# A graph network on one core: the opening's loads, edge products and one-hots in another order

### Which function is being tuned?

```python
h = relu(layernorm(x))                           # 128 x 768
nodes = h @ Wn.T + bn                            # the node projection
edge_proj = edge_attr_256 @ We.T + be            # 2048 x 768
for l in range(3):
    msgs = nodes[src] + nodes[dst] + edge_proj
    agg = segment_sum(msgs, dst)
    t = relu(layernorm(concat([nodes, agg]) @ W1[l].T + b1[l]) * ln_g[l] + ln_b[l])
    nodes = t @ W2[l].T + b2[l] + nodes
# then self-attention over the nodes (8 heads of 96, Wqkv, Wo), added to nodes and x,
# and a second network with 12 heads of 64 (attention over the edges, on layernorm(x)), added to x
```

### What was edited?

SyncE issues the loads in another order: the first edge piece is split in two, x comes behind both, the first weight group is loaded in two halves, and the small constants move from ScalarE's queue to SyncE's, ahead of `we`. The bias split and its nine transfers move from VectorE and SyncE to GpSimd. The one-hots are made by one broadcast comparison for each piece instead of one for each tile, and the source one-hots come before the statistics of x. On TensorE the first warming run is 34 products instead of 42, 20 more stand behind the fourth edge tile, and tiles 8 to 15 stand between the first passes of the node projection; the turned counts come later. ScalarE rounds the destination one-hots before the standard deviation and the first weights before the relu.

```diff
@@ -20,7 +20,8 @@
 HC = C // 2
 HF = D // 2
 ET = E // 128
-EF_LOADS = (0, 4, 8, 12, ET)
+EF_LOADS = (0, 2, 4, 8, 12, ET)
+EF_PARTS = len(EF_LOADS) - 1
 NH0, DH0 = 8, 96
 NH1, DH1 = 12, 64
 QG = HF // DH0
@@ -28,7 +29,7 @@
 NG = NH1 // ZG
 Z_BANKS, T_BANKS = (6, 7, 0), (4, 5, 6)
 EPS = 1e-5
-WARM, REST = 42, 24
+WARM, REST = 34, 24
 SCALE = DH0 ** -0.5
 SLOPE = 0.2
 MASKED = -1e30
@@ -195,7 +196,8 @@
         in_x, in_idx, in_we, in_wo, in_small, in_bias = map(
             sem, ["in_x", "in_idx", "in_we", "in_wo", "in_small", "in_bias"])
         in_brow = [sem(f"in_brow{i}") for i in range(3)]
-        in_ef = [sem(f"in_ef{i}") for i in range(4)]
+        in_ef = [sem(f"in_ef{i}") for i in range(EF_PARTS)]
+        in_first = sem("in_first")
         in_slot = [sem(f"in_slot{i}") for i in range(SLOTS)]
         hi_ready, lo_ready, job_used = sem("hi_ready"), sem("lo_ready"), sem("job_used")
         pool_step = sem("pool_step")
@@ -263,25 +265,21 @@
                     sp.wait_ge(lo_ready, 2 * (g - SLOTS) + 2)
                 sp.dma_start(ring[:, g % SLOTS, :, :], wstream[g]).then_inc(in_slot[g % SLOTS], 16)
 
-            sp.dma_start(idx_sb[:], idx).then_inc(in_idx, 16)
-            for i in range(4):
+            def load_edges(i):
                 es = slice(EF_LOADS[i], EF_LOADS[i + 1])
                 sp.dma_start(ef_sb[:, es, :], ef[:, es, :]).then_inc(in_ef[i], 16)
-                if i == 0:
-                    sp.dma_start(x_sb[:], x).then_inc(in_x, 16)
-                if i == 2:
-                    load(0)
-            for g in range(1, G_N):
-                load(g)
-            sp.wait_ge(bias_split, 1)
-            sp.wait_ge(brow_zero, 1)
-            r = 0
-            for i, rows in enumerate(((L + 1) * C, (L + 1) * C, L * C)):
-
-                for p in range(3):
-                    sp.dma_start(brow[32 * i + p:32 * i + p + 1, 0:rows * 128].rearrange("o (r n) -> o r n", n=128),
-                                 bias_p[r:r + rows, p, :]).then_inc(in_brow[i], 16)
-                r += rows
+
+            sp.dma_start(idx_sb[:], idx).then_inc(in_idx, 16)
+            load_edges(0)
+            load_edges(1)
+            sp.dma_start(x_sb[:], x).then_inc(in_x, 16)
+            load_edges(2)
+            sp.dma_start(ring[:, 0, 0:JU, :], wstream[0][:, 0:JU, :]).then_inc(in_first, 16)
+            sp.dma_start(ring[:, 0, JU:GU, :], wstream[0][:, JU:GU, :]).then_inc(in_slot[0], 16)
+            load_edges(3)
+            load_edges(4)
+            load(1)
+            sp.dma_start(small[:], small_in).then_inc(in_small, 16)
             sp.dma_start(we_sb[:], we).then_inc(in_we, 16)
             for g in range(G_N, GROUPS):
                 load(g)
@@ -317,6 +315,24 @@
                 nc.gpsimd.affine_select(out=sel[:], in_=sel[:], compare_op=ALU.not_equal, fill=1.0, base=-32 * part,
                                         pattern=[[-1, 2 * NH1]], channel_multiplier=1).then_inc(sel_ready, 1)
 
+            pool.wait_ge(in_bias, 16)
+            nc.gpsimd.tensor_copy(bias_p[:, 0, :], bias_sb[:]).then_inc(bias_split, 1)
+            pool.wait_ge(bias_split, 1)
+            nc.gpsimd.tensor_tensor(bias_r[:, 0, :], bias_sb[:], bias_p[:, 0, :], ALU.subtract).then_inc(bias_split, 1)
+            pool.wait_ge(bias_split, 2)
+            nc.gpsimd.tensor_copy(bias_p[:, 1, :], bias_r[:, 0, :]).then_inc(bias_split, 1)
+            pool.wait_ge(bias_split, 3)
+            nc.gpsimd.tensor_tensor(bias_p[:, 2, :], bias_r[:, 0, :], bias_p[:, 1, :], ALU.subtract).then_inc(bias_split, 1)
+            pool.wait_ge(bias_split, 4)
+            pool.wait_ge(in_ef[2], 16)
+            pool.wait_ge(brow_zero, 1)
+            r = 0
+            for i, rows in enumerate(((L + 1) * C, (L + 1) * C, L * C)):
+
+                for p in range(3):
+                    pool.dma_start(brow[32 * i + p:32 * i + p + 1, 0:rows * 128].rearrange("o (r n) -> o r n", n=128),
+                                   bias_p[r:r + rows, p, :]).then_inc(in_brow[i], 16)
+                r += rows
             pool.wait_ge(lo_ready, JOBS)
             nc.gpsimd.memset(ft[:, :, DH1:DH1 + 1], 1.0).then_inc(ft_ones, 1)
 
@@ -425,13 +441,17 @@
                                 stop=part == 1)
 
                 passes_hi(0, 0)
+                if ver == 0:
+                    edge_features(range(ET // 2, ET - 4))
                 passes_hi(1, 0)
+                if ver == 0:
+                    edge_features(range(ET - 4, ET)).then_inc(ef_psum, 1)
+                passes_lo(0, 0)
+                passes_lo(1, 0)
+                passes_hi(0, 1)
                 if ver == 0:
                     turn_counts()
                     nodes_shift(0)
-                passes_lo(0, 0)
-                passes_lo(1, 0)
-                passes_hi(0, 1)
                 passes_lo(0, 1)
                 if ver == 0:
                     edges_product()
@@ -488,16 +508,15 @@
                 products(bank, j, [aggT_hi[:, k, :] for k in ks], [aggT_lo[:, k, :] for k in ks],
                          (agg_lo_ready, 2 * l + part + 1), stop=part == 1)
 
-            edge_features(range(0, ET // 2))
-            pe.wait_ge(consts, 3)
-            xhat_turn(0)
-            edge_features(range(ET // 2, ET - 4))
-
+            edge_features(range(0, 4))
+            keep_warm(5, 20)
+            edge_features(range(4, ET // 2))
             pe.wait_ge(onehot_b, 2)
             for j in range(ET):
                 mm = pe.matmul(banks[6][:, 0:128], oh_srcb[:, j, :], oh_dstb[:, j, :], start=j == 0, stop=j == ET - 1)
             mm.then_inc(count_psum, 1)
-            edge_features(range(ET - 4, ET)).then_inc(ef_psum, 1)
+            pe.wait_ge(consts, 3)
+            xhat_turn(0)
             nodes_product(0, 0)
 
             for l in range(L):
@@ -705,7 +724,6 @@
         @block.scalar
         def _(act):
             act.dma_start(bias_sb[:], biases).then_inc(in_bias, 16)
-            act.dma_start(small[:], small_in).then_inc(in_small, 16)
 
             def std_of(n):
                 act.wait_ge(stats_ready, n + 1)
@@ -759,17 +777,22 @@
             act.wait_ge(consts, 3)
 
             nc.scalar.activation(spare[:], eps[:], ACT.Sqrt)
-            act.wait_ge(onehot_f, 4)
+            act.wait_ge(onehot_f, EF_PARTS)
+            nc.scalar.copy(oh_dstb[:], oh_dst[:]).then_inc(onehot_b, 1)
             std_of(0)
-            nc.scalar.copy(oh_dstb[:], oh_dst[:]).then_inc(onehot_b, 1)
-            turned_relus(0)
-            high(0)
+            act.wait_ge(in_first, 16)
+            nc.scalar.copy(w_hi[:, 0, :, :], ring[:, 0, 0:JU, :]).then_inc(hi_ready, 1)
+            turned_relu(0, 0, None, hT_hi, hT_hi_ready)
             high(1)
+            turned_relu(0, 0, None, hT, hT_ready)
+            turned_relu(0, 1, None, hT, hT_ready)
+            act.wait_ge(hT_ready, C)
+            nc.scalar.copy(hT_hi[:, HC:C, :], hT[:, HC:C, :]).then_inc(hT_hi_ready, HC)
+            high(2)
             act.wait_ge(ef_psum, 1)
             for k in range(2):
                 ins = nc.scalar.copy(ef_sumT[:, k, :], banks[k][:, 0:128])
             ins.then_inc(ef_ready, 1)
-            high(2)
             high(3)
             high(J_N)
             nodesT_high(0, 0)
@@ -908,23 +931,18 @@
 
             V.memset(pick[:], 0.0).then_inc(pick_ready, 1)
             V.memset(brow[:], 0.0).then_inc(brow_zero, 1)
-            dve.wait_ge(pick_ready, 1)
-            for i in range(3):
-                V.memset(pick[32 * i:32 * i + 3, i, :], 1.0).then_inc(pick_ready, 1)
             dve.wait_ge(in_idx, 16)
             dve.wait_ge(consts, 3)
             link(V.tensor_copy(idxf[:], idx_sb[:]))
-            for j in range(ET):
-                ins = V.tensor_scalar(oh_dst[:, j, :], iota[:], idxf[:, 1, j:j + 1], None, ALU.is_equal)
-                if j + 1 in EF_LOADS:
-                    ins.then_inc(onehot_f, 1)
-
-
-            dve.wait_ge(in_bias, 16)
-            link(V.tensor_copy(bias_p[:, 0, :], bias_sb[:]))
-            link(V.tensor_tensor(bias_r[:, 0, :], bias_sb[:], bias_p[:, 0, :], ALU.subtract))
-            link(V.tensor_copy(bias_p[:, 1, :], bias_r[:, 0, :]))
-            V.tensor_tensor(bias_p[:, 2, :], bias_r[:, 0, :], bias_p[:, 1, :], ALU.subtract).then_inc(bias_split, 1)
+            def one_hot(dst, side, js):
+                n = js.stop - js.start
+                return V.tensor_tensor(dst[:, js, :], iota[:].unsqueeze(1).to_broadcast([128, n, 128]),
+                                       idxf[:, side, js].unsqueeze(2).to_broadcast([128, n, 128]), ALU.is_equal)
+
+            for i in range(EF_PARTS):
+                one_hot(oh_dst, 1, slice(EF_LOADS[i], EF_LOADS[i + 1])).then_inc(onehot_f, 1)
+            one_hot(oh_srcb, 0, slice(0, ET)).then_inc(onehot_b, 1)
+
 
             def stats_half(half, src):
                 return V.bn_stats(stats[:, half, :], src)
@@ -945,9 +963,10 @@
             link(stats_half(1, x_sb[:, HF:D]))
             aggregate_stats()
```

(7 more changed lines are left out.)

### What did one profiled run look like?

How to read it: one execution, slowest core, us unless ns; L and a number is a source line. 1 busy time by engine, 2 the same in 40 slices (tenths; PEclk the granted TensorE clock), 3 DMA queues, 4 the chain that set the end, 5 groups by cost and what they waited for, 6 DMA issues and landing times.

```text
span 160.2 us, 2710 instructions
## 1 busy us (share of the span) xinstructions
PE 149.0 (93%) x1017; PEld 138.5 (86%) x1017; DVE 136.5 (85%) x230; ACT 109.3 (68%) x183; POOL 5.1 (3%) x22
## 2 busy tenths in 40 slices
PE   6599999999979999979999979999999999979990
PEld 6599999998959999959999959999999979956780
DVE  6983997999979999888999978997969997474974
ACT  3057813987596799778598769498596997147860
POOL 6000000000000000000000000000000000000023
PEclk9959999999999999999999999999999999999997
DMA  4999999999999999967778970049900000000002
GB/s 91 335 422 408 269 404 426 428 418 423 426 421 423 416 423 398 375 282 251 290 248 313 347 324 5 2 110 264 207 12 0 2 4 0 0 0 4 0 0 98
DMA packets 5826, 37.13 MB, mean 232 GB/s; under 512 B 1044, under 2 KB 1622, under 8 KB 2390
## 3 DMA queue, kind: packets, MB, share of 16 engines
q1 hardware_dynamic: 5593, 36.77, 61.8%
q10 hardware_dynamic: 221, 0.20, 0.5%
HBM read 36.52 MB, written 0.39 MB: 230 GB/s over the span
## 4 chain that ended last, share of the span: by engine, by line
PE 82%; DVE 9%; DMA 4%; ACT 2%; issue 1%; SPq 0%; DVEq 0%
PE bank L359 17%; PE bank L356 17%; PE bank L365 17%; PE bank L403 6%; DMA shared<-ef 4%; DVE xhat L940 3%; PE bank L481 3%; PE bank L386 2%; PE bank L589 2%; PE bank L593 2%; PE bank L585 2%; PE bank L346 2%; PE bank L392 2%; DVE stats L930 1%; PE bank L691 1%; PE bank L552 1%
## 5 line engine op out<-in xcount | busy, mean ns | idle before, releaser
L985 DVE TENSOR_TENSOR w_lo<-ring,w_hi 128x1152 fp32r<-128x1152 f32 x52 | 68.8, 1351 | 1.9 <-ACT w_hi L756 1.8
L756 ACT CAST w_hi<-ring 128x1152 fp32r<-128x1152 f32 x52 | 58.7, 1158 | 8.1 <-PE bank L365 4.4
L356 PE MATMUL bank<-w_hi,aggT_hi 128*128 128x384 f32 x84 | 19.9, 344 | 0.0
L359 PE MATMUL bank<-w_lo,aggT_hi 128*128 128x384 f32 x84 | 19.3, 338 | 0.0
L365 PE MATMUL bank<-w_hi,aggT_lo 128*128 128x384 f32 x84 | 19.0, 341 | 0.0
L356 PE MATMUL bank<-w_hi,nodesT_hi 128*128 128x384 f32 x72 | 18.0, 358 | 0.0
L359 PE MATMUL bank<-w_lo,nodesT_hi 128*128 128x384 f32 x72 | 16.5, 337 | 0.0
L365 PE MATMUL bank<-w_hi,nodesT_lo 128*128 128x384 f32 x72 | 16.4, 335 | 0.0
L359 PEld LDWEIGHTS bank<-w_lo,aggT_hi 128*128 128x128 f32 x84 | 14.9, 188 | 0.4 <-DVE w_lo L985 0.4
L356 PEld LDWEIGHTS bank<-w_hi,aggT_hi 128*128 128x128 f32 x84 | 14.7, 188 | 0.5 <-ACT aggT_hi L722 0.5
L365 PEld LDWEIGHTS bank<-w_hi,aggT_lo 128*128 128x128 f32 x84 | 14.7, 188 | 0.1
(11 more groups left out here) (153 smaller groups left out, 224.1 us busy)
## 6 DMA issues: line engine op xcount, KB each, us to landing
ring<-wstream SPq DMA_DIRECT2D x26, 1152.0 KB, 10.2
ring<-wo SPq DMA_DIRECT2D x1, 2304.0 KB, 13.2
shared<-ef SPq DMA_DIRECT2D x4, 512.0 KB, 7.7
we_sb<-we SPq DMA_DIRECT2D x1, 768.0 KB, 6.3
x_sb<-x SPq DMA_DIRECT2D x1, 384.0 KB, 6.4
out<-ring SPq DMA_DIRECT2D x3, 128.0 KB, 1.7
small<-small_in ACTq DMA_DIRECT2D x1, 161.0 KB, 5.8
brow<-bias_p SPq DMA_DIRECT2D x6, 6.0 KB
```

Of the source, the lines that this page charges most:

```text
L356: pe.matmul(bank[:, 0:HF], his[i], w_hi[:, js, i, :], start=start and i == 0, stop=False)
L359: pe.matmul(bank[:, 0:HF], his[i], w_lo[:, js, i, :], start=False, stop=False)
L756: nc.scalar.copy(w_hi[:, j % JSLOTS, :, :], ring[:, g % SLOTS, part * JU:(part + 1) * JU, :]).then_inc(hi_ready, 1)
L985: V.tensor_tensor(w_lo[:, j % JSLOTS, :, :], ring[:, g % SLOTS, part * JU:(part + 1) * JU, :], w_hi[:, j % JSLOTS, :, :].bitcast(F32), ALU ...
```

### What were the times without the change?

| what | before |
|---|---|
| time, median of 3 | 161.49 us |
| the profiled execution: time, span | 162.04 us, 160.2 us |
| TensorE, products busy | 149.0 us (93%) |
| VectorE busy | 136.5 us (85%) |
| ScalarE busy | 109.3 us (68%) |
| GpSimd busy | 5.1 us (3%) |
| chain that ended last: TensorE, VectorE, DMA | 82%, 9%, 4% |
| mean granted TensorE clock | 0.983 of full speed |

### Faster or slower?

Change in run time: +0.62%.

The changed kernel took 162.5 us, the median of 9 runs (162.29 to 162.95), against 161.59 us before (9 runs, 161.17 to 162.06). The ratio is 1.0062, 95% interval 1.0049 to 1.0075: it is 0.9 us slower, where 159.7 us was forecast. The profiled execution after took 162.44 us, its span is 160.6 us, its mean granted clock 0.990. TensorE is busy for 150.4 us instead of 149.0, GpSimd for 14.4 instead of 5.1.

The account below looks back on a forecast made before the run. TensorE, busy for 93% of the span, was taken to bound the kernel; 1.6 us won, less 0.3, plus 0.5, was summed as 1.7: 161.5 - 1.7 = 159.8 us. It predicted 159.7 us, 8 times in 10 between 158.0 and 161.3.

Parts of the forecast that it names:

- The first edge product near 5 us, no idle stretch, clock up.: Opening on TensorE: two half-size tiles land near 5 us, ending the 1.8 us idle; warming products probably keep the clock up.
- GpSimd's bias rows, named as the way to a slower kernel: Nine transfers issued from GpSimd might land after 21 us, stalling TensorE some 3 us: 163 us; slower had chance 0.10.
- xhat at 10.7 us, the projection from about 12.5 us.: Before the node projection: source one-hots precede the statistics, so xhat comes at 10.7 us; projection starts near 12.5, not 17.52.
- x, said to land near 7 us "still": Load of x in the opening: claimed to land near 7 us, as in the kernel before.
- "From there TensorE is packed.": From the projection's start near 12.5 us TensorE has no gaps, with eight edge tiles (3.7 us) inside; 1.6 us won net.
- The edge product's wait for VectorE's copies out of the counts' bank (degree, mask, vlr), taken off with 0.3 us.: At the edge product: less work covers its wait for the vlr copies, so 0.3 us is lost.
- 0.5 us added for weights no longer held behind the bias rows.: Weight loads: no longer queued behind the bias rows, they were to win 0.5 us.
- The half clock of the page of before as a loss of 1.5 us, to be won back.: Opening before: clock 0.50 from 8.2 to 10.0 us; about 1.5 us lost on the first 32 edge products.
- The sum.: Whole kernel: 1.6 us won, less 0.3, plus 0.5, stated as 1.7 us, from 161.5 to 159.8 us.
- a start at 16.2 us instead of 17.52: Node projection: with the eight edge tiles inside it counted, worth a start at 16.2 us, about 1.6 us won net.

### Why was the prediction wrong?

The main cause of the measured outcome is one moved block: the products that turn the counts, and the node bias behind them, were put behind the first pass that needs the second weight group. Moved in the kernel before, and nothing else changed, they made it slower by the factor 1.0063 (162.55 us), as slow as the whole change (1.0062, 162.5 us). Moved back in the changed kernel, they gave 161.23 us. The block costs 1.0 to 1.3 us, and all the rest of the change together wins 0.3 us (161.23 against 161.56 us, ratio 0.9981, 0.9966 to 0.9995), where 1.8 us were forecast.

- **The first edge product near 5 us, no idle stretch, clock up.** Right: 4.87 us, and a clock of 1.00. GpSimd's bias rows, named as the way to a slower kernel, did not hold TensorE up: no row of the trace after shows it waiting for them.
- **xhat at 10.7 us, the projection from about 12.5 us.** The start was met (12.66 us), but by two misses that cancel. xhat came at 9.95 us: the comparisons for the destination one-hots took 2.6 us instead of 3.2, and the bias split had left VectorE. Then 2.7 us passed to the first product of the projection, where 1.8 were forecast: TensorE turned xhat only at 11.70 us, behind the 16 count products (1.06 us). x, said to land near 7 us "still", landed at 8.0 us before and at 6.9 us after (its issue plus 6.4 and 4.8 us).
- **"From there TensorE is packed."** This is the step that failed. The forecast followed x, xhat and the first weight group, and never asked when the second one lands. It lands at 18.2 us after and, by ScalarE's start on it, at 18.4 us before (between 18.0 and 19.2 us in six traces of kernels that load it whole). With 1.16 us to round it and 1.37 us for the remainder, TensorE cannot take `w_lo` of job 2, the first job of that group, before 20.8 us after, whatever it did earlier. In the trace of before this `w_lo` was ready at 20.98 us and taken at 22.45, so the bound was hidden 1.5 us deep, and that trace had the half clock. In the kernel before with the longer warming run and a clock of 1.00 it was ready at 21.16 us and taken at 21.99, 0.8 us deep. Work that came earlier could win little more than that. The changed kernel ran into the bound with less work in hand, as the counts no longer stood in front of it.
- **The edge product's wait for VectorE's copies out of the counts' bank (degree, mask, vlr), taken off with 0.3 us.** Right as a mechanism, too small. The counts come 1.8 us later than before (21.45 us against 19.69 us), and only the bias (0.33 us) and one lo pass (0.52 us) stand between them and the edge product, where 2.9 us of products stood. VectorE's copies hold the chain from 22.48 to 23.57 us, 1.1 us, of which those 0.85 us are covered; the edge product's first pair, behind the idle time, then takes 0.46 us where before each took 0.22 us. That is 0.5 us in all. The forecast priced this one and not the other, as large: in front of job 2's low pass TensorE has no counts to do and stands 0.3 us, and the pass then takes 0.79 us instead of 0.52 us.
- **0.5 us added for weights no longer held behind the bias rows.** Nothing came of it. The second group was issued ahead of the bias rows before as well, and the loads that did move up (`we` and the third group) are wanted only later. The second group lands within 0.3 us of where it did: in every stretch from 5.3 to 20 us of the trace after, the DMA engines are busy for a share of 1.00 or more, so its bytes wait behind other bytes. The Trainium skill (DMA: Bandwidth & Descriptors, Issuing engines are not separate DMA queues) says that transfers issued by different engines run on the same DMA engines and interleave, so that spreading the issue saves only the sequencer's time. The trace agrees: GpSimd's nine issues took 4.73 us where SyncE's took 7.08 us, and no weights came sooner for it.
- **The half clock of the page of before as a loss of 1.5 us, to be won back.** It was mostly no loss. The kernel before with 62 instead of 42 warming products had a clock of 1.00 through the opening and took 161.36 us, 0.2 us less (ratio 0.9983, 0.9966 to 1.0000). Low clock and idle time in the page of before lay ahead of waits for data, which would have taken the time anyway. Nor was it the usual case: of 48 further runs of that kernel, 40 had a mean clock above 0.990, too high for such a stretch, which alone takes 0.010 off the mean; one was below 0.99.
- **The sum.** Its terms, 1.6 less 0.3 plus 0.5, give 1.8 us and not 1.7, which is the 159.7 us that was forecast in the end. And a start at 16.2 us instead of 17.52 would be worth 1.3 us, not 1.6. Neither slip explains a kernel that is 0.9 us slower.

The sums, from the traces. After, TensorE starts its fifth pass of the projection at 18.70 us, behind all edge tiles and four passes of 0.52 us. So it stands where a kernel that had all edge tiles done and started the projection at 16.6 us would; before, it started at 17.52 us. This is 0.9 us won. Much of it is the half clock of that one trace: the old opening at a clock of 1.00 started at 16.45 us where only the block was moved, and at 17.04 us with the long warming run. From there to the first layer the changed kernel needs 1.1 us more for the same products, the 0.5 and 0.6 us of the two waits: 0.2 us later at the first layer (28.24 against 28.07 us).

From the first layer's bias product on, little differs: in the eight profiled executions the time less the start of that product is 133.9 to 134.0 us with the old opening and 134.1 to 134.3 us with the new one. By this, as an estimate, the medians put that start at 27.6 us for the kernel before, as in the trace with the long warming run (27.61 us), at 28.3 us for the changed one, and at 27.0 us for the changed one with the block moved back. So without the block the change wins about 0.6 us in the opening and loses 0.3 us later, at 49 us, told below; with it, it loses 0.7 and 0.3 us, near the 0.9 us measured.

Why the rest of the change wins no more than that is argued from the traces. In the five traces with the new opening the place reached, counted as above, is that of a start between 16.15 and 17.0 us; the old opening at a clock of 1.00 started at 16.45 and 17.04 us. So the head start itself was small, and the forecast had measured it against the one page with the half clock. The landing of the second group was not what held the kernel with the block moved back: with the first half of that group there 1.5 us earlier as well it took 161.32 us, no less than the 161.23 us.

### What carries over to other kernels?

Before giving an engine an earlier start, find the second and third thing that it waits for, and date each by its landing and not by when it is used: a bound that lies hidden 0.8 to 1.5 us deep caps the gain near that. Work that needs no late data belongs ahead of a wait, and a product whose result another engine must copy wants other products behind it, at least as long as the copies take; here, moving one such block cost twice. Measure a head start against more than one trace. Judge a clock drop by what follows it: if the next waits are for data, it is no prize, and one profiled execution may show what few others do.

### What did the runs show of the hardware?

GpSimd was slow beside VectorE's one-hots. The bias split took VectorE 0.22 us for each rounding of 66x128; the second rounding took GpSimd 2.23 us, after:

```profile
4.36 0.74 POOL L319 CAST bias_p<-bias_sb 66x128 bf16<-66x128 f32 x1
...
5.99 2.23 POOL L323 CAST bias_p<-bias_r 66x128 bf16<-66x128 f32 x1
```

It ends at 8.22 us, just after VectorE's row of comparisons, 5.11 us long from 2.97 us, ends at 8.08 us; the last of them is one operation of 2.51 us. Two other operations of this size took GpSimd 0.74 and 0.75 us, also beside comparisons. The Trainium skill (SBUF — State Buffer, Who interferes with whom) says that a VectorE instruction with two SBUF inputs contends with a GpSimd instruction that reads SBUF, and that the ports they share are an exclusive lock. The trace agrees in this place: 2.23 us for a rounding that took 0.74 us the first time, ending just after the long one. No run here takes the comparisons away, so it is not shown by experiment.

Broadcast comparisons saved a little: the source one-hots took 2.51 us in one operation of 128x2048, where 16 of 128x128 took 2.69 us before; the destination one-hots took 2.6 us in five, where 16 took 3.23 us.

All five kernels with the new opening have a gap in ScalarE in the first layer, ahead of the same instruction, that none of the three with the old one has. After:

```profile
46.97 2.20 ACT L740 ACTIVATE hT<-bank,small 128x128 f32<-128x128 f32 x6
49.57 0.51 ACT L749 CAST aggT_hi<-hT 128x384 fp32r<-128x384 f32 x1 [0.40 <-ACT hT L740]
49.99 1.16 ACT L774 CAST w_hi<-ring 128x1152 fp32r<-128x1152 f32 x1
```

The gap is 0.39 or 0.40 us in each of the five traces, wherever in time the instruction falls (from 48.05 to 49.57 us), and absent in the later layers. The stretch from the first layer's second statistics to the second layer's aggregation is 12.64 to 12.70 us long with it and 12.36 to 12.41 us without, so it costs about 0.3 us. It goes with the new kernels and not with the time at which the instruction falls. The change altered ScalarE's program ahead of that place, but other engines' programs too, and no run altered ScalarE's alone; the cause stays open.
